# Graph message passing on one core: scalar features copied from memory instead of spread by TensorE, half products on GpSimd, and a rewritten node stage

## The chip, the cores and the metric

The kernel runs on one core of one Trainium2 chip. Its engines are TensorE (PE, with its weight loads as PEld), VectorE (DVE), ScalarE (ACT), GpSimd (POOL) and the sequencer SyncE (SP), which here only issues transfers. The metric is the device time of one launch in microseconds, smaller is better.

## What is computed

There are 50,000 nodes with 160 features (64 scalars `x0`, and 32 vectors `x1` of 3 components) and 25,000 edges. Cut to its core, the reference is:

```
xj0, xj1 = split(x[dst])                       # features at one end of the edge
m0 = (xj0*d)@wm000/sqrt(96) + (xj1 . r)@wm110/sqrt(288) + xj0@lm0/8        # 64 scalars
m1 = ((xj0@wm011) x r + (xj1*d)@wm101)/sqrt(96) + xj1@lm1/sqrt(32)         # 32 vectors
agg = segment_sum(merge(m0, m1), src, num_segments=N)
a0, a1 = split(agg);  x0, x1 = split(x)
u0 = (einsum('eu,ev,uvw->ew', x0, a0, wu000)
      + einsum('euk,evk,uvw->ew', x1, a1, wu110)/sqrt(3)) / sqrt(5120)
u1 = (einsum('eu,evk,uvw->ewk', x0, a1, wu011)
      + einsum('euk,ev,uvw->ewk', x1, a0, wu101)) / 64
out = layernorm(2*x + merge(u0 + x0@lu0/8, u1 + x1@lu1/sqrt(32)))
```

The update `u` is linear in the aggregate, so the kernel computes it edge by edge and adds the results up per node.

## The kernel before

The edges are cut into 49 tiles of 512 (T). For each tile the features of both ends are fetched by indirect transfers (L333, L335), the messages `a0` (64 scalars, doubled to 128 rows) and `a1` (vectors) are made, and the bilinear update is done in S = 8 steps. `acc0` and `acc1` are two PSUM banks that collect the update of one tile.

One step s of the loop consists of these parts (names as in the code):

- `fill_a` (L798), two halves: PE spreads 8 scalars `x0` with 0/1 selector weights over 128 rows into PSUM; DVE multiplies each half by `a0` (L690, L695) into `PA`.
- `fill_b` (L807): PE spreads 4 vectors `x1`, one bank for each component; DVE multiplies by `a1` (L703) into `PB`. POOL adds the three components for two steps at once (`add_components`, L388 and L390) into `QB`.
- `fill_z` (L812, L813): PE multiplies weights with `a0` and `x0`; DVE multiplies the two banks by the vectors (L711, 3072 elements per row) into `ZZ`.
- `contract_a` (L821), `sums` (L842, with L848 for `QB`) and once a tile `contract_b` (L830): PE contracts `PA`, `ZZ` and `QB` into `acc0` and `acc1`.

PE runs one step behind DVE: while DVE makes the products of step s, PE contracts those of step s-1. The order is written out by hand, and each engine waits on semaphores that count (`filled`, `made`). PSUM: three banks `low`, two banks `high`, one `spare` bank, `acc0`, `acc1`.

Between the parts PE works off the *pieces* of the neighbouring tiles, in the order of the table `AUX_AT` (L71): `xt`, `sx0` to `sx4`, `ft0` to `ft4` (transposes), `xr`, `a0`, `a1` for the next tile, and `ul`, `ud` for the one before. Each goes to the spare bank or to the third low bank, and ACT copies it out (`evac`, L500, and `evac_vector`, L506). `a0` ends in `RX`; `xr` and `a1` are copied to 32 rows of `RX` and spread to 96 more by three transfers from ACT's queue (`replicate`, L513). The `sx` pieces carry x in three bf16 parts, scalars in `sx0` and `sx1`, vectors in the other three.

POOL also splits x (L347, L351), makes the edge features (L364 to L368), marks repeated targets within a tile (`mark_prior`, L397; ACT does the rest in `repeats`) and issues four scatter-adds a tile into `acc` in memory (L378), each waiting for the one before. SP zeroes `acc` at the start with 49 transfers of 640 KB (L270), while tiles 0 and 1 run.

After the last tile comes the node stage, 49 node tiles of 1024 rows: PE forms `2x + x@lu` (L977, L980), DVE adds the aggregate (L737, L739) and makes statistics and scale (L743 to L765), ACT takes the root (L634) and normalizes (L641), and the result is stored (L648). x and `acc` are loaded through rings of four buffers.

Of the kernel before, what the change touches and what calls it, by code (L numbers as in the profile page):

```python
# [36 lines left out]
def chunk_u(c):  # L37

    s, i = divmod(c, 4)
    return 32 * (s // 4) + 8 * i + 2 * (s % 4) + np.arange(2)  # L40


def selectors():
    row = np.arange(128)[:, None]
    m = np.arange(128)[None, :]
    live, r, tile = row % 32 < 24, row % 8, row // 32
    parts = [live & (r == 2 * n + m // 64) for n in range(4)]
    parts += [live & (r == 4 * n + m // 32) for n in range(2)]
# [22 lines left out]
AUX_AT = {(0, 1): ["xt"],  # L71
# [6 lines left out]
IN_LOW = [a for (s, point), names in AUX_AT.items() if point == 2 for a in names]  # L78
NEEDS = {"xr": "sx4", "a1": "ft2", "a0": "ft4",
         "ud0": "ul0", "ud1": "ul1"}  # L80
ORDER = [a for at in sorted(AUX_AT) for a in AUX_AT[at]]
# [3 lines left out]
NFRONT = len(FRONT)  # L85


class Pos:


    def __init__(self, before, order):
        self.before = before
        self.order = order
        self.at = {a: n for n, a in enumerate(order)}

# [3 lines left out]
    def bank_free(self, name):  # L99


        same = [n + 1 for a, n in self.at.items() if n < self.at[name] and (a in IN_LOW) == (name in IN_LOW)]
# [4 lines left out]
def prologue_pos():  # L107
    return Pos(0, FRONT)
# [7 lines left out]
def tail_pos():  # L116
    return Pos((TILES - 1) * NAUX + (2 * NFRONT - NAUX) + len(BACK), BACK)


def build(nc, x, xT, xQ, idx, srcT, attr, wm, w000, w110, wt, wl, c_sel, c_eyeb, c_eye, c_fold, c_place, c_sum,  # L120
# [4 lines left out]
    with ctx:  # L125
# [38 lines left out]
        arena = sb("arena", [128, 36, T])  # L164
        PA = arena[:, 0:8, :].rearrange("p (g i) e -> p g i e", g=2)
        PB = arena[:, 8:20, :].rearrange("p (g k) e -> p g k e", g=4)
        QB = arena[:, 20:24, :].rearrange("p (g i) e -> p g i e", g=2)
        ZZ = arena[:, 24:36, :].rearrange("p (g n) e -> p g n e", g=2)
# [12 lines left out]
        one = sb("one", [P, 1])  # L181
        sidx = sb("sidx", [P, J], i32)

        sizes = (TN, TN // JQ, JN * C, JN * C)
        starts = [NB * sum(sizes[:n]) for n in range(4)]
        xa, xb, ya, yo = (flat_arena[:, o:o + NB * w].rearrange("p (b f) -> p b f", b=NB)
                          for o, w in zip(starts, sizes))
        tail_arena = flat_arena[:, starts[3] + NB * sizes[3]:]
        stats, mv, ve, sd, r0, hv, rs, nb = (
            tail_arena[:, o * NB * JN:(o + w) * NB * JN].rearrange("p (b j w) -> p b j w", b=NB, w=w)  # L190
            for o, w in ((0, 6), (6, 2), (8, 1), (9, 1), (10, 1), (11, 1), (12, 1), (13, 1)))
        ve, sd, r0, hv, rs, nb = (a[:, :, :, 0] for a in (ve, sd, r0, hv, rs, nb))

        psum = ctx.enter_context(nc.psum_tensor("banks", [128, 8, 512], f32))
        low, high = psum[:, 0:3, :], psum[:, 3:5, :]
        spare, acc0, acc1 = psum[:, 5, :], psum[:, 6, :], psum[:, 7, :]

        def bank_of(name):

            return low[:, 2, :] if name in IN_LOW else spare  # L200
# [16 lines left out]
        filled, made = sem("filled"), sem("made")  # L217
# [9 lines left out]
        nx_in = [sem(f"nx_in{b}") for b in range(NB)]  # L227
# [4 lines left out]
        n_step, n_rs0, n_rs = sem("n_step"), sem("n_rs0"), sem("n_rs")  # L232
# [6 lines left out]
        def op_after(t, s, o):  # L239

            return t * NV + (OPS * s + o + 1)
# [4 lines left out]
        def _(sp):  # L246
# [816 lines left out]
```

## Time and profile before

| | |
|---|---|
| Time, three runs | 3472.26, 3473.87, 3474.41 us (median 3473.87) |
| Profiled execution | 3478.95 us, of which the span is 3477.0 us |
| Busy share of the span | DVE 90%, PE 89%, POOL 58%, ACT 33% |
| Mean granted TensorE clock | 0.96 |
| Moved by transfers | 254.42 MB, mean 73 GB/s |

The profile lists busy time by engine, by 40 slices of the span, and by line of the code. Busy time of PE counts pipelined matmuls side by side; the start-to-start spacing in the timeline says what one costs in a stream. A row's bracket `[0.41 <-issue]` is the idle time of the engine just before it and what ended that. Times within the span start at its first instruction.

### The profile page before, as it was taken

To read this page: it belongs to the slowest core of one execution; us is meant where nothing else is said; L and a number is where in the kernel's file an instruction comes from. 1 tells how busy PE (TensorE), PEld (TensorE's weight loads), DVE (VectorE), ACT (ScalarE), POOL (GpSimd) and SP (SyncE) were. 2 spreads that over 40 slices of the span, in tenths; PEclk is the share of its full clock that TensorE was granted. 3 is DMA by queue.
4 is the path that set the end of the run, shared out by engine and by line. 5 is a ranking of instruction groups with operands and counts; after the bars stand their busy time and mean duration, and the time that the engine had idled before them with its cause. 6 is when DMAs were issued, how large, how long until landed. Compare 5 with 4: busy or idle time off the path is not lost.

```text
span 3477.0 us, 62068 instructions
## 1 busy us (share of the span) xinstructions
PE 3092.6 (89%) x21805; PEld 1124.9 (32%) x21805; DVE 3130.1 (90%) x2797; ACT 1161.4 (33%) x2855; POOL 2002.1 (58%) x1329
## 2 busy tenths in 40 slices
PE   5899999999999999999999999999999999995655
PEld 1223333233233332332323323323233233323554
DVE  4889999999999999999999999999999999995998
ACT  3223333233332332333323323333233233322666
POOL 5566666657666666666666666666666666642000
PEclk9999999999999999999999999999999999997786
DMA  5821211212212122122121221221212212114998
GB/s 191 287 42 32 50 36 40 43 32 44 39 34 52 32 42 41 32 44 40 33 52 32 41 42 32 45 40 36 47 32 42 41 32 46 40 22 130 345 345 296
DMA packets 124692, 254.42 MB, mean 73 GB/s; under 512 B 19568, under 2 KB 83056, under 8 KB 124336
## 3 DMA queue, kind: packets, MB, share of 16 engines
q10 hardware_dynamic: 21168, 89.94, 9.9%
q1 hardware_dynamic: 56256, 112.64, 9.6%
q0 software_dynamic: 47040, 48.21, 8.7%
q8 instruction: 216, 3.54, 0.4%
q14 instruction: 12, 0.10, 0.0%
HBM read 112.62 MB, written 80.28 MB: 55 GB/s over the span
## 4 chain that ended last, share of the span: by engine, by line
PE 68%; DVE 16%; issue 8%; ACT 3%; ACTq 2%; DMA 2%; SPq 1%; POOL 1%; DVEq 0%; POOLq 0%
PE banks L842 18%; PE banks L821 17%; PE banks L812 11%; PE banks L798 5%; DVE arena L711 3%; PE banks L883 3%; PE banks L807 3%; DVE arena L743 3%; DVE arena L695 2%; DVE arena L703 2%; PE banks L898 2%; DVE arena L690 2%; ACTq L513 2%; PE banks L889 1%; PE banks L893 1%
## 5 line engine op out<-in xcount | busy, mean ns | idle before, releaser
L711 DVE TENSOR_TENSOR arena<-banks,RX 128x3072 f32<-128x3072 f32 x392 | 1314.2, 3353 | 68.8 <-PE banks L813 62.6
L821 PE MATMUL banks<-arena,W 128*32 128x512 f32 x6272 | 902.0, 601 | 0.0
L842 PE MATMUL banks<-arena,sum 128*32 128x512 f32 x4704 | 769.2, 610 | 2.0 <-POOL arena L390 1.1
L703 DVE TENSOR_TENSOR arena<-banks,RX 128x1536 f32<-128x1536 f32 x392 | 686.3, 1751 | 56.1 <-PE banks L807 48.6
L388 POOL TENSOR_TENSOR arena<-arena 128x1024 f32<-128x1024 f32 x196 | 469.7, 2396 | 357.0 <-DVE arena L703 356.6
L690 DVE TENSOR_TENSOR arena<-banks,RX 128x1024 f32<-128x1024 f32 x392 | 476.7, 1216 | 94.7 <-PE banks L798 94.7
L848 PE MATMUL banks<-arena,W 128*32 128x512 f32 x1176 | 561.3, 600 | 0.0
L695 DVE TENSOR_TENSOR arena<-banks,RX 128x1024 f32<-128x1024 f32 x392 | 476.9, 1216 | 57.0 <-PE banks L807 37.5
L812 PE MATMUL banks<-RX,WT 64*128 64x512 f32 x784 | 465.0, 674 | 29.7 <-DVE arena L695 23.3
L390 POOL TENSOR_TENSOR arena<-arena 128x1024 f32<-128x1024 f32 x196 | 463.3, 2364 | 15.4
L813 PE MATMUL banks<-XT,WT 64*128 64x512 f32 x784 | 465.0, 674 | 0.0
L378 POOL DMA_INDIRECT acc<-UL,sidx x196 | 315.5, 1610 | 215.1 <-DMA acc<-UL,sidx 135.4
L798 PE MATMUL banks<-ST,sel 32*128 32x512 bf16 x1568 | 303.7, 386 | 66.2 <-DVE arena L711 33.5
L842 PEld LDWEIGHTS banks<-arena,sum 128*32 128x32 f32 x4704 | 158.7, 111 | 569.3 <-issue 455.8
L821 PEld LDWEIGHTS banks<-arena,W 128*32 128x32 f32 x6272 | 181.8, 109 | 350.3 <-issue 339.4
L500 ACT ACTIVATE FT<-banks 128x512 f32<-128x512 f32 (+1 forms) x245 | 140.2, 592 | 436.7 <-PE banks L883 433.5
L397 POOL TENSOR_TENSOR prior<-same,earlier 128x512 f32<-128x512 f32 x49 | 63.2, 1291 | 380.5 <-ACT same L552 380.5
L500 ACT ACTIVATE ST<-banks 128x512 bf16<-128x512 f32 x245 | 139.8, 591 | 358.9 <-PE banks L878 358.9
L977 PE MATMUL banks<-WL,arena 128*128 128x128 f32 x784 | 141.5, 355 | 120.5 <-DMA arena<-xQ_dram 104.0
L333 POOL DMA_INDIRECT G<-x_dram,icur x196 | 193.5, 987 | 93.3 <-issue 83.8
L807 PE MATMUL banks<-ST,sel 32*128 32x512 bf16 x1176 | 164.4, 387 | 81.0 <-ACT UL L500 53.0
L798 PEld LDWEIGHTS banks<-ST,sel 32*128 32x128 bf16 x1568 | 73.5, 91 | 491.1 <-issue 351.6
(83 smaller groups left out, 3563.3 us busy)
## 6 DMA issues: line engine op xcount, KB each, us to landing
RX<-RX ACTq DMA_DIRECT2D x294, 192.0 KB, 3.3
acc<-zeros SPq DMA_DIRECT2D x49, 640.0 KB
arena<-acc SPq DMA_DIRECT2D x49, 640.0 KB, 5.5
out_dram<-arena ACTq DMA_DIRECT2D x49, 640.0 KB, 5.8
arena<-xT_dram SPq DMA_DIRECT2D x49, 512.0 KB, 6.0
rows<-srcT_dram SPq DMA_DIRECT2D x49, 256.0 KB, 3.1
arena<-xQ_dram SPq DMA_DIRECT2D x49, 128.0 KB, 6.1
G<-x_dram,icur POOLq DMA_INDIRECT x196
```

The costliest lines, as they stand in the source:

```text
L388: pool.tensor_tensor(q, PB[:, g:g + 2, 0, :], PB[:, g:g + 2, 1, :], ALU.add).then_inc(q_half, 1)
L390: pool.tensor_tensor(q, q, PB[:, g:g + 2, 2, :], ALU.add).then_inc(q_made, 1)
L690: dve.tensor_tensor(PA[:, h, 0:2, :], low[:, 0:2, 0:T], a0, ALU.mult).then_inc(made, 1)
L695: dve.tensor_tensor(PA[:, h, 2:4, :], high[:, 0:2, 0:T], a0, ALU.mult).then_inc(made, 1)
L703: dve.tensor_tensor(PB[:, s % 4, :, :], low[:, 0:3, 0:T], RX[:, par, 4:7, :], ALU.mult).then_inc(made, 1)
L711: dve.tensor_tensor(ZZ[:, h, :, :].rearrange("p (n k) e -> p n k e", n=2), high[:, 0:2, 0:T].rearrange("p n (k e) -> p n k e", k=1) .to_br ...
L798: last = pe.matmul(banks[:, q, 0:T], sel[r, SEL2 + s % 4, :], ST[r, par, s // 4, :], start=True, stop=True)
L812: pe.matmul(high[:, 0, 0:T], WT[0:64, s, :], RX[0:64, par, 0, :], start=True, stop=True)
L813: pe.matmul(high[:, 1, 0:T], WT[64:128, s, :], XT[64:128, par, :], start=True, stop=True).then_inc(filled, 1)
L821: last = pe.matmul(acc0[32 * q:32 * q + 32, 0:T], W000[:, 4 * s + i, o:o + 32], PA[:, s % 2, i, :], start=(s == 0 and half == 0), stop=False)
L842: last = pe.matmul(acc1[32 * k:32 * k + 32, 0:T], sum4[:, 28 - 4 * s:60 - 4 * s], ZZ[:, s % 2, 3 * n + k, :], start=(s == 0 and n == 0), s ...
L848: last = pe.matmul((acc1, acc0)[n][96:128, 0:T], W110[:, c, 32 * n:32 * n + 32], QB[:, (c // 2) % 2, c % 2, :], start=(c == 0 and n == 0), ...
```

## The change

- **Scalars by transfer.** `fill_a`, `sx3` and `sx4` go. PE's piece `xt` (x0 transposed) is stored to a small table `xs` in memory (`keep_x0`), and for each step two transfers copy 4 rows each of it, spread to 64 partitions, straight into `PA` (`copy_x0`): 8 KB to each of 128 partitions, 1 MB a step. `PA` grows from 2 to 4 buffers; the copy for step s+4 is issued when the contraction of step s is done.
- **a0 kept in PSUM.** `a0` gets a bank of its own, and DVE multiplies the copied scalars in place by that bank (`scalars`, 2048 elements per row). For s = 0, 1, 3, 5 DVE does half of it and POOL the other half (`share`), reading `a0` from `RX`. The piece `a0` of the next tile therefore waits until the last `scalars` of this tile is done.
- **Own banks.** Vector spreading goes through two banks in 12 pairs a tile (`fill_p`, `vectors`), `fill_z` through two of its own, and each has its own semaphores. `contract_a` is one block of 8 matmuls.
- **Queues.** The three `RX` transfers for `xr` and `a1` move from ACT to SP. The zeroing of `acc` moves from SP to ACT: 36 transfers between the 12 evacuations ahead of the first tile, 13 more in tile 0.
- **Node stage.** Written out without loops; x has 21 buffers in memory that is free by then, 7 of them filled during the last tile and 14 at its end; of the scale computation DVE keeps only the reciprocal, POOL does the rest (`node_scale`). Marking of repeats is done one tile earlier.

```diff
+SHARED = (0, 1, 3, 5)
...
+            def keep_x0(t, par, pos):
+
+                sp.wait_ge(aux_evac, pos.after("xt"))
+                sp.dma_start(xs[F0 * (1 - par):F0 * (1 - par) + F0, :], XT[64:128, 1 - par, :]).then_inc(xs_in, 16)
+
+            def copy_x0(t, s, par):
+
+                for h in range(2):
+                    u = F0 * par + 8 * s + 4 * h
+                    sp.dma_start(PA[64 * h:64 * h + 64, s % 4, :, :].rearrange("p i e -> p (i e)"),
+                                 xs[u:u + 4, :].rearrange("(a i) e -> a (i e)", a=1).to_broadcast((64, 4 * T))
+                                 ).then_inc(pa_in[s % 4], 16)
...
+                for s in range(S):
+                    if s < 4 or front:
+                        sp.wait_ge(a_used, t * S + (s + 1))
+                    if s < 4:
+                        copy_x0(t, s + 4, par)
+                    elif front:
+                        copy_x0(t + 1, s - 4, 1 - par)
+                        if s == 4:
+                            replicate(1, 1 - par, pos, "xr", x1_in)
+                        elif s == 5:
+                            replicate(4, 1 - par, pos, "a1", a1_in)
...
+            def share(t, s, par):
+
+                pool.wait_ge(pa_in[s % 4], pa_landed(t, s))
+                if s == SHARED[0]:
+                    pool.wait_ge(aux_evac, a0_after(t))
+                half = PA[:, s % 4, 2:4, :]
+                pool.tensor_tensor(half, RX[:, par, 0:1, :].to_broadcast((128, 2, T)), half, ALU.mult).then_inc(ps_made, 1)
...
+            for a, name in enumerate(FRONT):
                 piece(name, 0, 1, pro)
...
+                for n in range(3):
+                    zero(3 * a + n)
...
+                def scalars(s):
+                    b, n = s % 4, 2 if s in SHARED else 4
+                    if s == 0:
+                        dve.wait_ge(aux_evac, a0_after(t))
+                    dve.wait_ge(pa_in[b], pa_landed(t, s))
+                    dve.tensor_tensor(PA[:, b, 0:n, :], a0_bank[:, :, 0:T].to_broadcast((128, n, T)), PA[:, b, 0:n, :],
+                                      ALU.mult).then_inc(pa_made, 1)
...
+                for m in range(S // 2):
+                    vectors(3 * m)
+                    scalars(2 * m)
+                    vectors(3 * m + 1)
+                    both_t(2 * m)
+                    vectors(3 * m + 2)
+                    scalars(2 * m + 1)
+                    both_t(2 * m + 1)
...
+                elif name == "a0" and not (isinstance(t, int) and t < 0):
+
+                    pe.wait_ge(pa_made, t * S + S)
...
+                for m in range(S // 2):
+                    s = 2 * m
+                    if m == 0 and back:
                         pe.wait_ge(aux_evac, pos.before)
...
                     fill_z(t, s, par, fresh)
...
+                    pieces(m, 0)
+                    fill_p(t, 3 * m + 1, par, fresh)
+                    if m or back:
+                        u, v = (t, s - 1) if m else (t - 1, S - 1)
+                        contract_a(u, v)
+                        sums(u, v)
+                        if m == 0:
+                            contract_b(u, S // 2 - 1)
+                    pieces(m, 1)
+                    fill_p(t, 3 * m + 2, par, fresh)
+                    pieces(m, 2)
+                    fill_z(t, s + 1, par, fresh)
+                    pieces(m, 3)
+                    if m < S // 2 - 1:
+                        fill_p(t, 3 * m + 3, par, fresh)
+                    elif front:
+                        pe.wait_ge(aux_evac, pos.after("sx2"))
+                        fill_p(t + 1, 0, 1 - par, False)
+                    if m == 0 and back:
                         pe.wait_ge(acc_evac, t * 2)
...
+                    contract_a(t, s, front)
+                    sums(t, s)
+                    pieces(m, 4)
```

How the instructions move, at three places. On DVE, one step of the loop before (L690 and L695 are the scalar products, L703 the vectors, L711 the product with both banks of `fill_z`):

```order
L690 TENSOR_TENSOR arena<-banks,RX 128x1024
L694 REGISTER_ALU
L695 TENSOR_TENSOR arena<-banks,RX 128x1024
L702 REGISTER_ALU
L703 TENSOR_TENSOR arena<-banks,RX 128x1536
L710 REGISTER_ALU
L711 TENSOR_TENSOR arena<-banks,RX 128x3072
```

And on DVE one pair of steps of the change, s = 2 (all four scalar blocks) and s = 3 (two of four); L760 is `scalars`, L774 `vectors`, L783 `both_t`:

```order
L774 TENSOR_TENSOR arena<-banks,RX 128x1024
L760 TENSOR_TENSOR arena<-banks,arena 128x2048
L773 REGISTER_ALU
L774 TENSOR_TENSOR arena<-banks,RX 128x2x512
L782 REGISTER_ALU
L783 TENSOR_TENSOR arena<-banks,RX 128x3072
L773 REGISTER_ALU
L774 TENSOR_TENSOR arena<-banks,RX 128x1024
L760 TENSOR_TENSOR arena<-banks,arena 128x1024
L782 REGISTER_ALU
L783 TENSOR_TENSOR arena<-banks,RX 128x3072
```

Two steps had eight products and have seven; the vectors of two steps go in three products of 1024, and half of the scalar product of step 3 has left DVE.

On PE, around the piece `a0` (L889, L890) before, in step 6: it stands between the two halves of `fill_a` (L798), and only the bank wait (L872) is ahead of it:

```order
L821 MATMUL banks<-arena,W 32x512 x4
L790 REGISTER_ALU
L798 MATMUL banks<-ST,sel 128x512 x2
L872 REGISTER_ALU
L889 MATMUL banks<-FT,WM 128x512
L890 MATMUL banks<-FT,WM 128x512
L790 REGISTER_ALU
L798 MATMUL banks<-ST,sel 128x512 x2
```

In the change `a0` (L957, L958) comes after the last `fill_z` of the tile (L870, L871), with the wait for the last scalar product (L936) ahead of it; behind it stand the first pair of the next tile (L863) and the contraction of step 6 (L885, L907, L913):

```order
L870 MATMUL banks<-RX,weights 128x512
L871 MATMUL banks<-XT,weights 128x512
L936 REGISTER_ALU
L940 REGISTER_ALU
L957 MATMUL banks<-front,weights 128x512
L958 MATMUL banks<-front,weights 128x512
L858 REGISTER_ALU
L863 MATMUL banks<-ST,sel 128x512 x2
L885 MATMUL banks<-arena,weights 32x512 x8
L907 MATMUL banks<-arena,sum 32x512 x3
L913 MATMUL banks<-arena,weights 32x512
```

`a0` has moved from step 6 to behind the last `fill_z` of the tile, and the next tile's first pair and the contraction of step 6 stand behind its wait.

On POOL, the stretch from the second scatter (L378) to the third addition in a tile before:

```order
L333 DMA G<-x_dram,icur 128x160
L335 DMA XI<-x_dram,icur 128x160
L376 REGISTER_ALU
L378 DMA acc<-UL,sidx 50176x160
L385 REGISTER_ALU
L387 REGISTER_ALU
L388 TENSOR_TENSOR arena<-arena 128x1024
L389 REGISTER_ALU
L390 TENSOR_TENSOR arena<-arena 128x1024
```

And in the change, where L436 is the scatter, L445 `share` (here s = 5), L455 and L457 the addition:

```order
L436 DMA acc<-UL,sidx 50176x160
L391 DMA front<-x_dram,icur 128x160
L393 DMA front<-x_dram,icur 128x160
L441 REGISTER_ALU
L445 TENSOR_TENSOR arena<-RX,arena 128x1024
L452 REGISTER_ALU
L454 REGISTER_ALU
L455 TENSOR_TENSOR arena<-arena 128x1024
L456 REGISTER_ALU
L457 TENSOR_TENSOR arena<-arena 128x1024
```

Scatters stood in twos and now stand apart, with a half product and an addition between.

## Rows read from the trace of the kernel before

**Rows 1.** One line's instructions: L711, durations, first and last start.

```profile
L711 DVE TENSOR_TENSOR arena<-banks,RX x392: 3344/3357/3359, 52.6 to 3146.9; 128x3072 f32<-128x3072 f32 x196
```

**Rows 2.** Busy time by stretch: engines, then granted clock, transfer share, GB/s.

```profile
1500.00:2140.00 640.00, 601.67 (x4311) 197.48 (x4303) 595.11 (x325) 200.34 (x493) 414.47 (x275) 0.99 0.21 40
1504.00:1512.00 8.00, 6.38 (x51) 1.43 (x43) 8.00 (x6) 0.84 (x2) 6.83 (x4) 1.00 0.48 88
1512.00:1520.00 8.00, 7.84 (x44) 2.01 (x40) 6.09 (x4) 1.18 (x2) 2.25 (x2) 0.79 0.00 0
1520.00:1528.00 8.00, 7.19 (x56) 2.79 (x56) 7.82 (x6) 5.23 (x14) 4.23 (x3) 1.00 0.10 35
1568.00:1576.00 8.00, 6.38 (x51) 1.42 (x43) 8.00 (x6) 0.84 (x2) 7.03 (x4) 1.00 0.48 86
3240.00:3300.00 60.00, 36.25 (x200) 34.14 (x200) 54.97 (x270) 37.59 (x95) 0.00 (x0) 0.74 0.96 342
```

**Rows 3.** Timeline of DVE in the loop: start, duration, engine, line, operation.

```profile
1604.20 1.22 DVE L690 TENSOR_TENSOR arena<-banks,RX 128x1024 f32<-128x1024 f32 x1
1605.33 1.21 DVE L695 TENSOR_TENSOR arena<-banks,RX 128x1024 f32<-128x1024 f32 x1
...
1608.12 3.35 DVE L711 TENSOR_TENSOR arena<-banks,RX 128x3072 f32<-128x3072 f32 x1
1611.39 1.21 DVE L690 TENSOR_TENSOR arena<-banks,RX 128x1024 f32<-128x1024 f32 x1
```

**Rows 4.** Timeline of PE in the loop.

```profile
1560.98 0.69 PE L812 MATMUL banks<-RX,WT 64*128 64x512 f32 x1
...
1562.04 0.63 PE L842 MATMUL banks<-arena,sum 128*32 128x512 f32 x3
...
1563.78 1.04 PE L821 MATMUL banks<-arena,W 128*32 128x512 f32 x8
1564.75 0.39 PE L798 MATMUL banks<-ST,sel 32*128 32x512 bf16 x2
1565.07 1.13 PE L889 MATMUL banks<-FT,WM 128*128 128x512 f32 x2
...
1566.99 0.39 PE L798 MATMUL banks<-ST,sel 32*128 32x512 bf16 x2
...
1581.02 0.66 PE L875 MATMUL banks<-eye,XI 128*128 128x128 f32 x4
```

**Rows 5.** Groups by line: busy us, mean ns, idle before and its releasers.

```profile
L798 PE MATMUL banks<-ST,sel 32*128 32x512 bf16 x1568 | 303.7, 386 | 66.2 <-DVE arena L711 33.5 <-DVE arena L690 22.4 <-issue 8.9
L878 PE MATMUL banks<-eyeb,SX 128*128 128x128 bf16 x980 | 89.7, 223 | 26.1 <-ACT XT L500 16.5 <-POOL SX L351 7.5 <-ACT ST L500 1.4
L388 POOL TENSOR_TENSOR arena<-arena 128x1024 f32<-128x1024 f32 x196 | 469.7, 2396 | 357.0 <-DVE arena L703 356.6
L378 POOL DMA_INDIRECT acc<-UL,sidx x196 | 315.5, 1610 | 215.1 <-DMA acc<-UL,sidx 135.4 <-issue 59.3 <-ACT UL L500 7.9
L333 POOL DMA_INDIRECT G<-x_dram,icur x196 | 193.5, 987 | 93.3 <-issue 83.8 <-ACT FT L500 2.9 <-POOL icur L321 2.7
```

**Rows 6.** Timeline of POOL behind the last tile: the second of four scatters.

```profile
3172.04 1.56 POOL L378 DMA_INDIRECT acc<-UL,sidx  x1 [2.78 <-DMA acc<-UL,sidx]
```

**Rows 7.** Timeline of the start: first evacuation, first product, zeroing on SP's queue.

```profile
23.98 0.59 ACT L500 ACTIVATE XT<-banks 64x512 f32<-64x512 f32 x1
...
47.89 1.22 DVE L690 TENSOR_TENSOR arena<-banks,RX 128x1024 f32<-128x1024 f32 x1 [46.67 <-PE banks L798]
...
56.18 19.90 SPq L270 DMA_DIRECT2D acc<-zeros  x14
```

**Rows 8.** Timeline of DVE in the node stage, one node tile.

```profile
3283.57 1.23 DVE L737 TENSOR_TENSOR arena<-banks,arena 128x1024 f32<-128x1024 f32 x1
...
3287.21 0.64 DVE L748 BATCH_NORM_AGGREGATE arena<-arena 128x2 f32<-128x6 f32 x8
...
3289.17 1.23 DVE L737 TENSOR_TENSOR arena<-banks,arena 128x1024 f32<-128x1024 f32 x1
```

More of the change, by code:

```diff
@@ L85, with __init__ @@
 NFRONT = len(FRONT)
+Z_BANK, P_BANK, SPARE_BANK, A0_BANK = 0, 2, 4, 5
 class Pos:
-    def __init__(self, before, order):
+    def __init__(self, before, order, banks=(SPARE_BANK,)):
         self.before = before
@@ L94, in __init__ @@
         self.at = {a: n for n, a in enumerate(order)}
+        self.bank = {a: A0_BANK if a == "a0" else banks[n % len(banks)] for n, a in enumerate(order)}
     def after(self, name):
@@ L181, in build @@
         one = sb("one", [P, 1])
+        eps = sb("eps", [P, 1])
         sidx = sb("sidx", [P, J], i32)
[L184 to L191, printed above, removed]
@@ L194, in build @@
+        late += [weights[:, n * XW:(n + 1) * XW] for n in range(3)]
+        xslots = early + late
+        NXS = len(xslots)
         psum = ctx.enter_context(nc.psum_tensor("banks", [128, 8, 512], f32))
[L195 to L200, printed above, removed]
+        z_banks, p_banks = psum[:, Z_BANK:Z_BANK + 2, :], psum[:, P_BANK:P_BANK + 2, :]
@@ new lines, in copy_x0, with replicate @@
+            def copy_x0(t, s, par):
[4 more added lines that the diff above has]
+                                 ).then_inc(pa_in[s % 4], 16)
+            def replicate(first, other, pos, name, done):
+                sp.wait_ge(aux_evac, pos.after(name))
+                for w in range(1, 4):
+                    sp.dma_start(RX[32 * w:32 * w + 32, other, first:first + 3, :], RX[0:32, other, first:first + 3, :]
+                                 ).then_inc(done, 16)
@@ new lines, in _ @@
+            load_rows(0, first=True)
+            pro = prologue_pos()
+            keep_x0(-1, 1, pro)
+            sp.wait_ge(xs_in, 16)
+            for s in range(4):
+                copy_x0(0, s, 0)
+            replicate(1, 0, pro, "xr", x1_in)
+            replicate(4, 0, pro, "a1", a1_in)
+            body(0, 0, True)
+            with sp.Fori(0, (TILES - 3) // 2) as i:
+                body(2 * i + 1, 1, True)
+                body(2 * i + 2, 0, True)
+            body(TILES - 2, 1, True)
@@ L413, in body @@
                     features(f, pos)
+                if back:
+                    scatter(b, 0, pos, first)
+                share(t, 3, par)
                 add_components(t, 1, fresh)
@@ L816, in contract_a, with fill_p @@
-            def contract_a(t, s, half):
-                pe.wait_ge(made, op_after(t, s, half))
-                for q in range(4):
-                    i = 2 * half + q // 2
-                    o = 32 * (q % 2)
-                    last = pe.matmul(acc0[32 * q:32 * q + 32, 0:T], W000[:, 4 * s + i, o:o + 32], PA[:, s % 2, i, :],
-                                     start=(s == 0 and half == 0), stop=False)
+            def fill_p(t, n, par, fresh):
+                if not (fresh and n == 0):
+                    pe.wait_ge(p_made, t * NP + n)
+                s, r = 2 * (n // 3), n % 3
+                for q, (v, k) in enumerate((((s, 1), (s, 2)), ((s, 0), (s + 1, 2)), ((s + 1, 0), (s + 1, 1)))[r]):
+                    i = (v // 2 + k) % 4
+                    rows = slice(32 * i, 32 * i + 32)
+                    last = pe.matmul(p_banks[:, q, 0:T], sel[rows, SEL4 + v % 2, :], ST[rows, par, k, :],
+                                     start=True, stop=True)
+                last.then_inc(p_filled, 1)
@@ L931, in body @@
-                    if s == 1:
-                        contract_a(u, v, 0)
-                    if lagging:
-                        contract_a(u, v, 1)
-                    if s == 0 and back:
-                        contract_b(u, S // 2 - 1)
-                    if s + 1 < S:
-                        fill_a(t, s + 1, 0, par, fresh)
-                    elif front:
-                        pe.wait_ge(aux_evac, pos.after("sx4"))
-                        fill_a(t + 1, 0, 0, 1 - par, False)
-                    pieces(s, 1)
@@ L952, in _ @@
             pe.wait_ge(aux_evac, NFRONT)
[L953 removed]
+            fill_p(0, 0, 0, True)
             body(0, 0, False, True)
```

511 lines of the change are left out of this document (242 added, 269 removed), and 9 rows, old and new, of the table AUX_AT.

## The prediction, made before the changed kernel ran

> **What bounds the kernel now.** I read the busy time by stretch first, then the timelines of DVE and PE inside one tile, then the groups by line, and last the start and the node stage. The tile loop runs from the first product at 47.9 to the end of the last L711 at 3146.9 + 3.4 [rows 1, 7]: 3102 us for 49 tiles, 63.3 us each. In its middle PE is busy 601.67 and DVE 595.11 of 640 us [rows 2], 59.5 and 58.9 us a tile: the reader is to see that neither has room to spare. Where DVE does not wait, a step takes 1611.39 - 1604.20 = 7.19 us [rows 3], 57.5 a tile; the other 5.8 us are waits for PE, which in turn waits for DVE to free its banks. POOL is at 414.47 of 640, 41.0 us a tile [rows 2]. In the node stage the transfers are busy 0.96 of the time at 342 GB/s [rows 2], and DVE goes from tile to tile in 5.60 us [rows 8].
>
> **The change part by part.** *PE, per tile.* `fill_a` goes: 303.7 / 49 = 6.2 us, and two of five `sx` pieces, 89.7 x 2/5 / 49 = 0.7 [rows 5]. Twelve vector pairs take the place of eight triples; a pair occupies 1565.07 - 1564.75 = 0.32 us [rows 4], so about 1.3 more. 59.5 - 6.2 - 0.7 + 1.3 = 53.9 us.
>
> *DVE, per tile.* 1024 elements cost 1.13 us start to start and 3072 cost 3.27 [rows 3], so 1.07 for each further 1024 and 2.20 for 2048. The change has 12 `vectors` (13.6), 4 half and 4 full `scalars` (4.5 and 8.8) and 8 `both_t` (26.2): 53.1 us instead of 57.5. That `scalars` reads PSUM and SBUF as the products before do is why I use their rate.
>
> Both engines now want about 53.5 us, so the waits between them decide. PE's blocks, by spacing [rows 4]: `fill_z` 1.06, `sums` 1.74, `contract_a` 2 x 0.97, so contraction and sums 3.68, `a0` 1.92, `contract_b` 1.0 (half a `contract_a`); for a piece I take `xt`'s duration, 0.66. In an inner pair, the first half: DVE does 1.13 + 2.20 + 1.13 + 3.27 = 7.73 us from one `both_t` to its next need of a pair, PE does 1.06 + 0.32 + 3.68 + 0.32 = 5.4 and two pieces, 6.7, which fits. Second half: DVE 1.13 + 1.13 + 3.27 = 5.53, PE 1.06 + 0.32 + 3.68 = 5.1 and two pieces, 6.4, which is 0.9 over; the next first half gives most of it back. I take 0.5 us a pair, 1.5 for three. The tile end is worse, and this is the wait that the change adds: `a0` may not start before the last scalar product. From there PE does `a0` 1.92, pair 0.32, contraction of step 6 3.68, `fill_z` 1.06, `xt` 0.66, pair 0.32 = 7.9 us, while DVE needs only 3.27 + 1.13 + 1.13 = 5.5 until it wants that pair: 2.4 us of waiting. Then PE has contraction, `contract_b` and a pair, 5.0, against DVE's 4.4: 0.6 more. Queued behind the waiting `a0` is the whole contraction of step 6. Sum: 53.1 + 1.5 + 3.0 = 57.6 us.
>
> *POOL, per tile.* Four half products at L388's 2.40 us [rows 5] bring 41.0 to 50.6; two smaller operations shrink, which I leave out. POOL works in order, and ahead of scatters it waits 215.1 / 49 = 4.4 us [rows 5]: 55.0 of 57.6. `share` and the additions feed `contract_a` and `sums`, so POOL's delays reach PE. The cost beyond 57.6 lies between nothing and those 4.4 us once more; I take 1.9, and so 59.5 us a tile.
>
> *Copies.* 8 steps x 1.05 MB = 8.4 MB a tile. No row shows a transfer to 64 partitions. The load of the edge rows, spread from memory to 128 partitions, ran at 35 GB/s with a share of 0.10, that is 350 GB/s of transfer time; the RX copies to 32 partitions at 86 / 0.48 = 179 [rows 2]. So 24 to 47 us of transfer time beside the present 0.21 x 63.3 = 13.3 [rows 2]; I take 40, nearer the RX row. Total 53, under 59.5: hidden, because each copy is issued about four steps ahead of its product and lasts at most 5.9 us. At 47 the cover is gone: 60.2 us a tile.
>
> By the Trainium skill (SBUF — State Buffer, Door 1: The DMA port swizzle) partitions 0 to 63 reach only as many ports as 0 to 31, and two transfers to the two halves serialize; it gives 196 GB/s. By that the copies take 43 us, the sum stays, and rival 3 below gains. The trace's 179 for 32 partitions agrees; no run here shows 64 yet.
>
> *RX copies on SP's queue.* Those of `a1` stand behind the copies for steps 0 and 1 of the next tile and are issued about 10 us before the first vector product. The rest of one copy (3.0 to 5.9 us) and their own 3.3 (0.59 MB at 179) end in time, or within the 2.4 us in which PE is late anyway: nothing.
>
> *Start.* ACT issues 33 zeroing transfers ahead of its last evacuation. SP issued 14 in 19.90 us, 1.42 each [rows 7], and at 342 GB/s one lasts 1.92. If they hide the present evacuation chain (47.89 - 23.98 = 23.9): 23.98 + 47 = 71, 23 us later than now. If nothing overlaps, at 1.92: 111, 63 later. I take 92, +44 us. Now the zeroing lies beside tiles 0 and 1.
>
> *Node stage.* DVE keeps 3287.21 + 0.64 - 3283.57 = 4.3 us [rows 8] and a reciprocal, 4.5. 21 of 49 x tiles are loaded before; 28 x 1.97 + 21 x 1.31 MB = 82.6 MB, 241 us at 342 GB/s, against 49 x 5.60 = 274. With four `acc` buffers and x loads that crowd into tiles 4 to 31, between -10 and -33; I take -22, and -3 for marking repeats earlier.
>
> *Sum,* against the profiled execution: 49 x (59.5 - 63.3) = -187, start +44, end -25: span 3477 - 168 = 3309, with the 1.95 us around it 3311. The median of the runs shown lies 5.1 below the profiled execution: 3306, I say 3305.
>
> **The rivals.**
>
> *1. The waits fit better (3180).* POOL hides in its slack and zeroing hides the evacuations: 57.4 us a tile, -289, +23, -30. For it: POOL idles 357 us ahead of L388 for DVE alone [rows 5]. Against it: 96% of POOL in order.
>
> *2. POOL becomes the bound (3405).* 55.0 us, the 4.4 again and 2.1 for waiting at `ud0` and for `a0`: 61.5 us a tile, -88, +44, -25.
> The Trainium skill (GPSIMD Engine Reference, Engine selection) speaks for this: it advises against two-input elementwise work on GpSimd, about twice as slow as VectorE. The trace has 2.40 against 1.13 us for 1024 elements.
>
> *3. Scatters queue behind copies (3655, slower).* Each scatter waits for the landing of the one before, 1.56 + 2.78 = 4.3 us on quiet queues [rows 6]. Between scatters POOL now has a half product, an addition of two operations and a gather (2.4 + 4.8 + 2.7 = 9.9 us, twice) and two gathers (5.4); a gather is two issues like L333, with the idle time ahead of them about 1.35 each [rows 5]. With the transfers 90% busy a landing may take far longer: at 12.5 us the waits are 2.6 + 2.6 + 7.1 = 12.3, on 50.6 + 1.6 (what POOL waits ahead of scatters for other things, (215.1 - 135.4) / 49) + 2.1 as in rival 2: 66.6 us a tile, +162, +44, -25. It ends slower than before from 63.3 - 19/49 = 62.9 us a tile, a landing of about 11.3 us. Against it: no landing in the trace is near that.
> The Trainium skill (DMA: Bandwidth & Descriptors, Queues, rings and completion order) says that an engine changes queues only after a whole packet of the other, so a scatter among 8 KB pieces waits; no run here shows by how much.
>
> *4. The clock (3500).* A stretch with PE busy 6.38 of 8 us was followed by one at 0.79 granted [rows 2], partly the lower level of 1.2 GHz instead of 2.4. PE is busy 91% instead of 94% of a tile. If the mean fell from 0.99 to 0.92, PE would need 4 us more a tile: 63.5, +10, +44, -25.
>
> That the relief doesn't reach PE at all is excluded: the 32 matmuls of `fill_a` in each tile are gone.
>
> **How the numbers follow.** Forecast 0.50 (3230 to 3340), rival 1 0.17, rival 2 0.16, rival 3 0.11, rival 4 0.06. A measurement of this kernel tells about 0.2%, 7 us. Faster: the forecast, rivals 1 and 2 and a little of 4, 0.85. Slower: rival 3 and most of 4, 0.13. Same: 0.02. The range from 3170 to 3450 holds the forecast, rival 2 and half of rival 1.
>
> **What would show it.** DVE's products 53 us a tile, spaced 1.13, 2.20 and 3.27; a period of 59.5; a DVE wait of about 2.4 us for the second pair of each tile and 0.6 behind it, PE waiting for the last L760 ahead of L957; POOL over 50 us a tile; the transfer share near 0.9 (0.6 if the copies run at 350); first product near 92; node tiles near 5 us. It is wrong if DVE waits for copies (L760 behind transfers), if scatters wait over 5 us, if the period is under 57 or over 62, or if the first product comes before 70.

## The result, and the profile of the changed kernel

The changed kernel takes 3434.72 us (median of 6 runs, 3427.72 to 3453.74) against 3473.66 for the kernel before: a ratio of 0.9893, 95% interval 0.9868 to 0.9919. It is faster by 1.1%, where I had forecast 4.9%. The time lies in my range of 3170 to 3450, but not within the 3230 to 3340 that I gave the forecast itself, which is 130 us too low. The profiled execution has a span of 3425.9 us, 117 more than the 3309 of my sum.

First, three lines' instructions over the whole run: durations in ns (least, median, most), first and last start.

```profile
L774 DVE TENSOR_TENSOR arena<-banks,RX x588: 1210/1223/1226, 101.2 to 3115.0; 128x1024 f32<-128x1024 f32 x196
...
L783 DVE TENSOR_TENSOR arena<-banks,RX x392: 3344/3347/3359, 105.8 to 3118.4; 128x3072 f32<-128x3072 f32 x196
...
L464 POOL TENSOR_TENSOR prior<-same,earlier x49: 1305/1854/1874, 156.1 to 3117.3; 128x512 f32<-128x512 f32 x49
```

The first product starts at 101.2 instead of 47.9 [rows 7], the last L783 ends at 3118.4 + 3.35 = 3121.8. So the start costs 53 us (forecast 44), the loop has (3121.8 - 101.2) / 49 = 61.6 us a tile (forecast 59.5; before 63.3), and behind the loop 304.1 us are left where there were 3477.0 - 3150.3 = 326.7: 22.6 less (forecast 25). Against my sum that is 9 us more at the start, 2.14 x 49 = 105 more in the loop and 2 more behind it, 116 of the 117: nearly the whole error is the tile's length.

L464, the marking of repeats, comes once a tile and serves as a clock. From the second to the 47th mark, over 45 tiles, the mean is 61.8 us, but they vary from 59.5 to 65.4. The busy time by stretch corresponds to [rows 2]; the second and third rows are two tiles that follow each other, the columns after the length are PE, weight loads, DVE, ACT and POOL, then the granted clock, the transfers' share and GB/s.

```profile
1500.00:2140.00 640.00, 575.86 (x4001) 196.73 (x3993) 561.52 (x293) 199.43 (x489) 512.04 (x325) 0.98 0.81 179
1404.30:1469.00 64.70, 57.81 (x383) 19.77 (x384) 53.25 (x28) 19.05 (x47) 49.24 (x33) 0.92 0.76 168
1469.00:1528.50 59.50, 53.09 (x381) 18.16 (x381) 52.57 (x28) 19.05 (x47) 49.22 (x33) 1.00 0.80 179
3200.00:3260.00 60.00, 38.28 (x229) 35.78 (x227) 47.37 (x220) 41.72 (x102) 15.80 (x82) 0.80 1.00 373
```

Of 640 us, PE now works 576 and DVE 562: both have room and yet the tile takes 61.8 us. The two tiles do the same work and differ by 5.2 us; one had a lower clock. Taking the 45 tiles this way, 25 have the full clock (0.985 or more) and a mean of 60.6 us, 20 have less (0.95 on the mean) and 63.4 us. The clock that the longer of the two tiles lost, 0.08 x 64.7 = 5.2 us, is as much as its extra length. The last row is the node stage: the transfers are at 1.00, so it is bound by them now, not by VectorE.

Who waited, all tiles together, as total us, times, longest us. First GpSimd, then VectorE, then TensorE.

```profile
POOL acc L436 <- DMA acc<-UL,sidx: 203.4, 43, 6.8
...
POOL acc L436 <- ACT UL L591: 158.3, 48, 8.0
```

```profile
DVE arena L774 <- PE banks L863: 382.1, 237, 98.8
...
DVE arena L774 <- DMA RX<-RX: 67.2, 48, 3.2
```

```profile
PE banks L957 <- DVE arena L760: 73.2, 48, 1.5
PE banks L894 <- POOL arena L457: 56.9, 45, 2.4
PE banks L946 <- POOL SX L409: 55.7, 47, 3.4
```

GpSimd waits for the landing of a scatter and for the evacuation of `ud`; VectorE for TensorE; TensorE, at `contract_b` (L894) and at the `sx` piece (L946), for GpSimd.

The groups by line (busy us, mean ns, idle before) show the products of scalar features (L760) without any wait for their copies, and GpSimd's half products (L445).

```profile
L760 DVE TENSOR_TENSOR arena<-banks,arena 128x1024 f32<-128x1024 f32 (+1 forms) x392 | 684.6, 1747 | 0.0
...
L445 POOL TENSOR_TENSOR arena<-RX,arena 128x1024 f32<-128x1024 f32 x196 | 493.2, 2527 | 0.7
```

The chain of waits shows how these close a ring; this is one tile of it (start, us, what), the one from 1469.0 to 1528.5.

```profile
1468.99 1.85 POOL prior L464
1470.84 2.35 POOL arena L455
...
1473.26 2.35 POOL arena L457
1475.61 0.88 POOL front L405
...
1477.12 0.93 POOL SX L409
...
1478.17 0.39 PE banks L946 x4
...
1490.72 0.76 PE banks L969 x4
1491.49 0.45 ACT UL L591
...
1492.77 0.35 POOL acc L436
...
1512.05 2.33 POOL arena L455
...
1517.01 9.60 DMA acc<-UL,sidx
...
1527.43 0.08 POOL acc L436
```

Read it from the end: the fourth scatter (1527.43) could not go before the third (1517.01) had landed, 9.6 us later. Marking and the fourth addition stand behind it in GpSimd's program, TensorE's `contract_b` and `sx0` stand behind the addition, `ud0` (L969) stands behind these on TensorE, and the next tile's first scatter (1492.77), with all that GpSimd has queued behind it, waits for `ud0`. Neither engine is full; each waits a while for the other, once per tile.

What the clock does about it is seen in stretches of the longer tile.

```profile
1404.00:1410.00 6.00, 4.66 (x36) 1.43 (x34) 4.56 (x3) 2.39 (x11) 5.92 (x4) 1.00 1.01 217
1410.00:1414.00 4.00, 2.33 (x14) 0.60 (x14) 1.08 (x1) 1.61 (x3) 3.37 (x4) 0.71 0.95 225
1414.00:1418.00 4.00, 4.00 (x14) 2.44 (x12) 3.09 (x3) 0.60 (x1) 4.00 (x3) 0.50 0.05 17
1418.00:1422.00 4.00, 4.00 (x20) 0.95 (x22) 4.00 (x3) 1.84 (x6) 3.92 (x3) 0.51 0.00 0
1422.00:1426.00 4.00, 4.00 (x28) 1.72 (x21) 0.87 (x1) 0.00 (x0) 4.00 (x4) 1.00 0.68 147
```

TensorE idles at the two waits for GpSimd (from 1408.7 to 1411.0 and ahead of 1413.5). From about 1411.7, within the second stretch, the granted clock is 0.50, that is 1.2 GHz, for 10 us; over the tiles that lose it, it stays there for 3 to 10 us. In the next tile PE was busy only 2.22 of 4 us at the same place, with waits of 1.5 and 1.1 us, and kept 1.00. Over the 45 tiles a longer first wait does not tell which lose the clock: one kept it behind 1.77 us, another lost it behind 0.98.

### The profile page after: what moved, and what is told of

It reads as the page before. It is cut to its first block, busy times and chain, and to the rows that moved or that the text cites. A ratio compares the mean times of both kernels' runs of the same rounds, so it can differ in the third digit from the quotient of the medians.

```text
span 3425.9 us, 56340 instructions
## 1 busy us (share of the span) xinstructions
PE 2890.2 (84%) x19845; PEld 1086.8 (32%) x19845; DVE 2843.0 (83%) x2310; ACT 1123.4 (33%) x2757; POOL 2477.9 (72%) x1866
## 4 chain that ended last, share of the span: by engine, by line
POOL 31%; issue 25%; PE 22%; DMA 15%; ACTq 3%; ACT 2%; DVE 1%; POOLq 1%; SPq 0%; DVEq 0%
DMA acc<-UL,sidx 14%; POOL arena L455 9%; POOL arena L445 7%; PE banks L885 6%; PE banks L907 5%; PE banks L870 4%; ACTq L602 3%; PE banks L966 3%; POOL prior L464 2%; POOL front L393 2%; POOL front L391 2%; POOL arena L457 2%; POOL acc L436 2%; POOL front L405 1%; POOL SX L409 1%
## 5 line engine op out<-in xcount | busy, mean ns | idle before, releaser
L783 DVE TENSOR_TENSOR arena<-banks,RX 128x3072 f32<-128x3072 f32 x392 | 1312.4, 3348 | 30.5 <-PE banks L871 30.5
L774 DVE TENSOR_TENSOR arena<-banks,RX 128x1024 f32<-128x1024 f32 x588 | 716.9, 1219 | 456.1 <-PE banks L863 382.1
L885 PE MATMUL banks<-arena,weights 128*32 128x512 f32 x6272 | 771.8, 611 | 0.0
L907 PE MATMUL banks<-arena,sum 128*32 128x512 f32 x4704 | 746.3, 594 | 27.8 <-POOL arena L457 25.5
L760 DVE TENSOR_TENSOR arena<-banks,arena 128x1024 f32<-128x1024 f32 (+1 forms) x392 | 684.6, 1747 | 0.0
L436 POOL DMA_INDIRECT acc<-UL,sidx x196 | 316.8, 1616 | 430.9 <-DMA acc<-UL,sidx 203.4
L913 PE MATMUL banks<-arena,weights 128*32 128x512 f32 x1176 | 554.9, 594 | 0.0
L455 POOL TENSOR_TENSOR arena<-arena 128x1024 f32<-128x1024 f32 x196 | 521.6, 2661 | 17.0 <-DVE arena L774 16.8
L445 POOL TENSOR_TENSOR arena<-RX,arena 128x1024 f32<-128x1024 f32 x196 | 493.2, 2527 | 0.7
L457 POOL TENSOR_TENSOR arena<-arena 128x1024 f32<-128x1024 f32 x196 | 465.4, 2375 | 15.4
L870 PE MATMUL banks<-RX,weights 64*128 64x512 f32 x784 | 460.6, 669 | 5.2 <-DVE arena L783 5.1
L871 PE MATMUL banks<-XT,weights 64*128 64x512 f32 x784 | 460.6, 669 | 0.0
L907 PEld LDWEIGHTS banks<-arena,sum 128*32 128x32 f32 x4704 | 192.5, 110 | 527.5 <-issue 526.0
L885 PEld LDWEIGHTS banks<-arena,weights 128*32 128x32 f32 x6272 | 166.0, 111 | 338.2 <-issue 327.3
L391 POOL DMA_INDIRECT front<-x_dram,icur x196 | 194.0, 990 | 106.2 <-issue 103.4
L863 PE MATMUL banks<-ST,sel 32*128 32x512 bf16 x1176 | 232.2, 392 | 2.9 <-DVE arena L774 1.5
L393 POOL DMA_INDIRECT front<-x_dram,icur x196 | 187.3, 956 | 60.8 <-issue 60.5
L597 ACT ACTIVATE RX<-banks 32x512 f32<-32x512 f32 x294 | 172.9, 588 | 105.2 <-PE banks L961 70.6
```

The lines of the kernel that those rows point to most:

```text
L436: pool.indirect_dma_start(acc, bass.IndirectOffsetOnAxis(ap=sidx[:, j:j + 1], axis=0), UL[:, j, :], None, compute_op=ALU.add).then_inc(sca ...
L445: pool.tensor_tensor(half, RX[:, par, 0:1, :].to_broadcast((128, 2, T)), half, ALU.mult).then_inc(ps_made, 1)
L455: pool.tensor_tensor(q, part[:, :, 0, :], part[:, :, 1, :], ALU.add).then_inc(q_half, 1)
L457: pool.tensor_tensor(q, q, part[:, :, 2, :], ALU.add).then_inc(q_made, 1)
L760: dve.tensor_tensor(PA[:, b, 0:n, :], a0_bank[:, :, 0:T].to_broadcast((128, n, T)), PA[:, b, 0:n, :], ALU.mult).then_inc(pa_made, 1)
L774: dve.tensor_tensor(out, p_banks[:, :, 0:T], by, ALU.mult).then_inc(p_made, 1)
```

## The experiments

Theory: the ring through GpSimd sets the tile. Rivals: GpSimd's bare work, the transfers, or VectorE with TensorE. All ratios are to the kernel before, with their 95% intervals; the changed kernel's is 0.9893.

**e1: the fourth addition ahead of the last scatter.**

```
-    if back: scatter(b, 3, pos)
     mark_prior(t)
     add_components(t, 3, fresh)
+    if back: scatter(b, 3, pos)
```

> The marking of repeats and the fourth addition are issued ahead of the tile's last scatter, not behind it. Theory (loop): in the changed kernel the fourth scatter waits 3.7 to 4.9 us for the third's landing, addition 4 stands behind that wait on GpSimd, TensorE's contract_b and sx0 stand behind the addition, and ud0, and with it the next tile's first scatter, stands behind TensorE: a ring through two engines of 61.8 us. The wait is then covered by 6.5 us of additions and marking, so the ring loses 3.7 to 4.9 us and VectorE's own 57.6 us per tile is next: 57.6 to 58.5 us per tile, 3240 to 3290 us. Rival (GpSimd's bare work of about 51 us and its issue gaps is the bound): the work stays the same, but the wait goes, same result only if the wait is GpSimd's, else no change: 3400 to 3435. Rival (the transfers, at a share of 0.81, slow everything alike): no change, 3420 to 3440.

3261.42 us, ratio 0.9396 (0.938 to 0.9412): 5% faster than the changed kernel, by moving one issue. Busy time by stretch, then GpSimd's waits:

```profile
1500.00:2140.00 640.00, 596.79 (x4256) 204.93 (x4253) 592.08 (x310) 210.19 (x520) 545.36 (x343) 1.00 0.85 189
```

```profile
POOL acc L436 <- ACT UL L591: 190.4, 48, 8.3
...
POOL acc L436 <- DMA acc<-UL,sidx: 19.1, 3, 6.7
```

The wait for landings is gone (203.4 to 19.1) and the transfers' share is higher than before, 0.85. The tile is 58.1 us, and 44 of 45 tiles keep the full clock. Split by the tiles' clock, 60.6 - 58.1 = 2.5 of the 3.7 us gained per tile are the ring and 1.2 are the clock; no run changed the clock alone, so the split is a reading of the traces.

**e2: three half products on GpSimd.**

```
-SHARED = (0, 1, 3, 5)
+SHARED = (0, 1, 3)
```

and without `share(t, 5, par)` in GpSimd's body.

> GpSimd makes three half products per tile, not four; VectorE makes the whole product of step 5 (1.13 to 2.20 us). Loop theory: the half product of step 5 lies in the ring, so the tile loses 2.4 us: 59.4 us per tile, about 3320 us. If VectorE or TensorE sets the tile: 1.07 us more per tile, about 3485 us. If the transfers set it: no change, 3425 to 3440.

3255.17, ratio 0.9374 (0.9356 to 0.9391). More work for VectorE, and 5% faster: VectorE was not the bound. The gain is larger than the theory's 2.4 us a tile: 35 tiles at the full clock have 57.5 (3.1 less), and only 10 instead of 20 have a lower one. The theory had missed one thing, that the wait for landings goes here too (203.4 to 37.0):

```profile
POOL acc L436 <- DMA acc<-UL,sidx: 37.0, 7, 7.9
```

The third scatter lands 5.5 us after its issue instead of 10.5 (medians, from the updates of the scatters' semaphore). So e2 opens the ring at the same place as e1, only by another way. Why it lands sooner is read from the queues under e6.

**e6: half of the copies.** The copies for steps 4 to 7 are not issued; those products are made on what steps 0 to 3 left, and wait for the contraction of four steps before instead. The main line of the edit:

```
-    if s < 4: copy_x0(t, s + 4, par)
```

> Steps 4 to 7 of a tile get no copies: their products are made in place on what steps 0 to 3 left (their values are not the reference's); half of the copies' 8.4 MB per tile goes. Loop theory: only the landing of the scatters gets shorter, by 1 to 2 us (before, with few transfers, the longest wait on a landing was 2.8 us, now 3.7 to 4.9): 59.5 to 60.8 us per tile, 3335 to 3390 us. Rival (transfers slow everything): VectorE's 57.6 us per tile, about 3240 us. Rival (GpSimd's bare work): no change, 3420 to 3440 us.

3418.74, ratio 0.985 (0.9834 to 0.9867): the volume of the transfers does not set the tile.

```profile
1500.00:2140.00 640.00, 577.01 (x4016) 198.47 (x4008) 558.89 (x293) 199.25 (x496) 514.95 (x324) 0.98 0.50 110
```

```profile
POOL acc L433 <- DMA acc<-UL,sidx: 188.1, 43, 7.0
```

With a share of 0.50 instead of 0.81 the tile is 61.3 us (this execution took 3395.98, 23 us less than the median, so at the median it is nearer 61.8), and the wait for landings is 188 us instead of 203. The shorter landing that I expected did not come. That does not clear the copies, though: the ones left out belong to the first half of a tile, and those that run beside the third scatter, for the next tile's first steps, are still there. These are the queues' packets in the 6 us behind the issue of a third scatter, first in the changed kernel (1517.01:1523), then in e6 (1488.73:1494.73), then in e2 (1546.51:1552.5). q1 carries the copies, q0 the scatters and gathers of GpSimd.

```profile
q1 hardware_dynamic: 230, 1.35, 104.9%
```

```profile
q1 hardware_dynamic: 228, 1.34, 105.7%
```

```profile
q1 hardware_dynamic: 248, 1.31, 97.3%
q0 software_dynamic: 144, 0.08, 10.4%
```

In the first two, q1 is full and q0 moves nothing for 6 us; in e2 the 0.08 MB of a scatter (128 rows of 640 bytes) get through. The same four gathers stand right behind the third scatter in all three, so they alone do not make the landing long. What differs is the order: in the changed kernel and e6 the two copies of a step are issued together with that scatter, 0.4 us ahead of its start and 0.2 behind it; in e2 they come 1.9 us behind it. It is so in the other traces: with four half products the copies come together with the third scatter, and its median landing is 9.9 to 11.1 us; with three (e2, c2, b2, b4) they come 1.8 to 1.9 us behind it, and the landing is 5.5 to 6.1. No run moved these copies alone, so that they hold up the scatter is read from the traces and not tested.

The run also prices a copy. The queue that carries them, in the changed kernel and here (packets, MB, share of the span):

```profile
q1 hardware_dynamic: 111136, 555.73, 68.7%
```

```profile
q1 hardware_dynamic: 79776, 350.18, 41.9%
```

205.6 MB fewer take 0.687 x 3425.9 - 0.419 x 3394.0 = 932 us less: 221 GB/s, 38 us a tile.

**e4: the copies of `a1` on ScalarE's queue, as before the change.**

```
     evac_vector(4, other, pos, name, aux)
+    act.wait_ge(aux_evac, pos.after(name))
+    for w in range(1, 4):
+        act.dma_start(RX[32*w:32*w+32, other, 4:7, :], RX[0:32, other, 4:7, :]).then_inc(a1_in, 16)
```

> The six... three copies of a1 within RX go out on ScalarE's queue right behind the evacuation, as before the change, not on SP's behind the scalar copies. In the changed kernel VectorE waits 1.25 to 1.4 us per tile for them (67 us in all). Theory (the ring through GpSimd sets the tile): VectorE has slack in it, so next to nothing comes of it: 0 to 0.6 us per tile, 3400 to 3435 us. Rival (VectorE sets the tile): 67 us less, 3370 us.

3518.81, ratio 1.015 (1.0118 to 1.0182): slower than all, and a miss for both theories.

```profile
1500.00:2140.00 640.00, 571.68 (x3886) 195.32 (x3884) 540.92 (x283) 192.89 (x481) 496.48 (x314) 0.95 0.78 172
```

```profile
DVE arena L775 <- DMA RX<-RX: 66.5, 48, 3.3
```

The wait for `a1`'s copies is the same on either queue, so the queue was not its cause. Tiles at the full clock take 61.1, 0.5 more; but only 12 of 45 have it, the other 33 take 64.6. Of the 89 us more (by the ratios), the full-clock tiles' 0.5 makes 25; the rest goes with the lower clock. TensorE's wait for the fourth addition is longer here (90.9 us in all instead of 56.9) and so is GpSimd's for landings (225.9); which of these is the cause, the runs do not show.

**c1: e1 and e4 together.**

> The fourth addition ahead of the last scatter and a1's copies on ScalarE's queue, together. With the ring opened the tile is 57.95 us, VectorE 53.6 us of it busy; the wait of 1.3 us for a1's copies now lies on a path with little slack. If VectorE and TensorE set the tile: 56.6 us, about 3200 us. If GpSimd's ring (its wait for ud0 is still 4 us per tile) sets it: no change from 3261 us.

3263.66, ratio 0.941 (0.9394 to 0.9426), the same as e1: with the ring opened, the queue of these copies costs nothing and the clock holds in 44 of 45 tiles. VectorE still waits 69.0 us for them.

**c2: c1 with three half products.**

> As the run before it, with three half products on GpSimd instead of four as well. GpSimd's ring loses 2.4 us more, VectorE gets 1.07 us more work. If VectorE and TensorE set the tile at 56.6 us: 57.7 us, about 3250 us, slower than the run before it. If GpSimd's ring still sets it: 55.5 to 56.5 us, 3140 to 3190 us.

3256.76, ratio 0.9389 (0.9373 to 0.9404). e1 and e2 don't add up: they open the same ring at the same wait. Neither of the times that I expected came: with 1.07 us more work for VectorE the time is no longer than c1's (the intervals overlap), and GpSimd's ring gives no 3140 to 3190 either. The tiles at the full clock take 57.5 us, 0.7 less than in c1, but only 33 of 45 have it.

**e3: all zeroing in tile 0.**

```
-    for n in range(3): zero(3 * a + n)                            # behind each piece of the start
-    if zeroing and m < 2: ...
+    if zeroing:
+        for n in range(5 * m + point, NT, 20): zero(n)
```

> All 49 zeroing transfers are issued during tile 0, none among the evacuations of the start. If the zeroings cost the start its time (my step: 33 of them ahead of the last evacuation): first product near 50 us, not 101. What the end gains depends on the first scatter, which waits for all zeroings: 31.4 MB at 345 GB/s take 91 us from about 25 us on, beside the copies, so that they end at 150 to 175 as now, and the first scatter, at about 50+60+25 = 135, waits 15 to 40 us: 3400 to 3425 us. If the copies and not the zeroings held the start: first product at 80 to 100, 3425 to 3440 us.

3419.38, ratio 0.9849 (0.9832 to 0.9866). First, the changed kernel's start: ACT's queue holds three zeroings for 24.8 us, and an evacuation waits behind them.

```profile
31.98 24.82 ACTq L602 DMA_DIRECT2D acc<-zeros  x3
56.84 0.60 ACT L591 ACTIVATE front<-banks 128x512 f32<-128x512 f32 x1 [24.29 <-issue]
```

In e3 the first product starts at 55.5, and then VectorE waits in the midst of tile 0; its timeline and the stretches:

```profile
55.50 1.23 DVE L772 TENSOR_TENSOR arena<-banks,RX 128x1024 f32<-128x1024 f32 x1 [53.19 <-DMA RX<-RX]
...
99.70 1.22 DVE L772 TENSOR_TENSOR arena<-banks,RX 128x1024 f32<-128x1024 f32 x1 [14.82 <-PE banks L861]
```

```profile
20.00:40.00 20.00, 11.70 (x51) 6.23 (x51) 0.00 (x0) 10.75 (x21) 13.04 (x14) 1.00 0.70 152
...
80.00:100.00 20.00, 3.79 (x26) 1.08 (x22) 5.18 (x4) 1.43 (x3) 8.40 (x7) 0.63 1.04 336
```

The start is 46 us earlier and 15 are kept: zeroing and copies fill the transfer engines up to 180 us, wherever the zeroing stands.

**c3: c1 with e3.**

> As c1 (addition first, a1 on ScalarE's queue), with all zeroings issued in tile 0 as in e3. The start's gain of 15 us should add to c1's time, whatever that is, since the transfers of the first 180 us set the start in both: c1's time less 10 to 20 us.

3255.88, ratio 0.9386 (0.937 to 0.9402): by the ratios 8 us less than c1, hardly more than the intervals leave open, and short of the 10 to 20 that I expected.

**b3: e1 with 10 zeroings ahead of everything and 39 in tile 0.**

> e1 with 10 zeroings issued ahead of everything else on ScalarE and 39 in tile 0. Theory (the start is bound by its transfers: in e3 their share was above 1.0 from 40 to 180 us, but 0.64 to 0.70 ahead of 40): the early zeroings use what was idle, (0.36+0.30) x 20 = 13 us, so about 15 to 20 us less than e1's 3261: 3240 to 3250 us. Rival (they hold up the gathers and weights of the first tile by as much): 3255 to 3270 us.

3251.40, ratio 0.9373 (0.9357 to 0.9388): by the ratios 8 us less than e1, with intervals that just overlap. The early zeroings did hold up the first tile (its first product is at 67.2, in e3 at 55.5), but what was idle is used.

**b1: e1 with the second pair of gathers behind the third addition.**

```
     if back: scatter(b, 1, pos)
-    if gathers: gather(1)
     share(t, 5, par)
     add_components(t, 2, fresh)
+    if gathers: gather(1)
```

> e1 (fourth addition ahead of the last scatter) with the second pair of gathers behind the third addition, not ahead of it. In e1 GpSimd still waits 3.7 us per tile for ud0, and TensorE waits for the ends of additions 2 and 3 (0.16 and 0.41 us in one tile) at its sums. If the ring through GpSimd still sets the tile there, the 2.6 us of the two gathers leave the stretch ahead of the third addition and TensorE's waits on it go: 0.6 us per tile or more, 3200 to 3235 us. Rival (TensorE's own 54 us and the small gaps between its instructions are the bound by now): no change from 3261 us.

3238.52, ratio 0.9331 (0.9315 to 0.9347): the fastest, 6.7% under the kernel before and 5.7% under the changed one. The tile is 57.8 us (43 tiles at the full clock, 57.7). In this stretch TensorE and VectorE are busy over 93%:

```profile
1500.00:2140.00 640.00, 599.13 (x4279) 206.75 (x4281) 595.67 (x312) 210.78 (x528) 550.63 (x347) 1.00 0.86 191
```

**b2: b1 with three half products; b4: b2 with b3's zeroing.**

> b1 with three half products on GpSimd. Ring: at least as fast as b1, 3190 to 3235. VectorE and TensorE set the tile: VectorE's 1.07 us more show in part, 3255 to 3290.

> All of it: fourth addition ahead of the last scatter, three half products, later gathers, early zeroings. b2's time less what b3 gains on e1: 3180 to 3250 us if both theories hold, 3255 or more if neither does.

b2: 3261.23, ratio 0.9405 (0.9387 to 0.9423); b4: 3248.93, ratio 0.9369 (0.9347 to 0.9391). Once GpSimd is out of the way the fourth half product is worth having: b2 is 26 us slower than b1 by the ratios, about 0.5 us a tile of VectorE's 1.07 (in the two traces the tiles differ by 0.3). Against both expectations, neither b2 nor b4 is faster than b1. b4 is 12 us under b2, near what b3 gained on e1, with intervals that overlap a little.

## Why the prediction was off, step by step

- **The failed step: "The cost beyond 57.6 lies between nothing and those 4.4 us once more; I take 1.9".** It was 4.2: 3.0 at the full clock and, by the split above, 1.2 by the clock. I added GpSimd's waits to GpSimd's work and compared the sum, 55.0, with the 57.6 of the other two, as if they ran side by side. They run in a ring: the landing wait delays the addition, the addition delays TensorE, and TensorE delays `ud0`, for which GpSimd then waits. My rivals 2 and 4 hold the two parts. Rival 2 gave 61.5 us a tile and 3405 with just these waits (4.4 and `ud0`), at a chance of 0.16; its name is misleading, as GpSimd is busy 512 of 640 us. Rival 4's clock fell in 20 of 45 tiles. Of my signs of being wrong, the scatters' waits came: GpSimd idles 430.9 us ahead of L436, 8.8 a tile, where I had drawn the line at 5.
- **PE 53.9, DVE 53.1, and 57.6 with their waits:** the work is right, the waits are right in size, but by luck. With the ring opened (e1), PE and DVE are busy 596.8 and 592.1 of 640 us, 54.2 and 53.8 per tile of 58.1; the waits are 4.3, forecast 4.5. They stand elsewhere than I said: in one tile of e1 VectorE's are 0.8, 0.6, 1.3, 1.1 and 0.3 us and none is 2.4, and `a0` waits 1.5 us for the last L760 (73.2 / 48).
- **POOL 50.6:** right, 512.04 / 640 x 61.8 = 49.5.
- **Copies, 40 us of transfer time, hidden:** right, 38 (e6), and L760 never waits. The Trainium skill (SBUF — State Buffer, Door 1: The DMA port swizzle) gives 196 GB/s for 64 partitions at 1 MiB. The 221 here, at half that size, lie above it and above the 179 of 32 partitions in [rows 2], but far below the 350 of 128.
- **`a1`'s copies, nothing:** VectorE does wait for them, 1.4 us a tile, which I had excluded. Moving them to ScalarE's queue leaves the wait as it is (e4, c1), so what it costs is not shown.
- **Rival 3:** the traces bear its reason out, but for the third scatter of a tile alone. That one lands 10.5 us after its issue while the copies fill q1, the first and second after 3.6 and 4.1 (medians). Counted as the rival does, from the issue of one scatter to that of the next, which the chain gives as 1527.43 - 1517.01, the third takes 10.4 here and 11.5 on the median. That is near its threshold of 11.3, but the threshold was wrong: the 1.6 us of the scatter's own issue stand in the landing and in POOL's 50.6, once too often per wait, and without them it is 12.8.
- **Start, +44:** +53. The reason was half right: the zeroing does stand ahead of the evacuations, but moving it keeps only 15 us (e3), since zeroing and copies together fill the transfer engines. The 1.42 us per zeroing of my lower bound came from the first 14 issues; all 49 in the kernel before take 1.89 each:

```profile
56.18 92.67 SPq L270 DMA_DIRECT2D acc<-zeros  x49
```

- **Node stage, -25:** -22.6, right. The bound that I named, the transfers, is reached: 373 GB/s at a share of 1.00 where I had 342.

## What to carry to other kernels

When two engines feed each other, work out the ring and not the fuller engine: follow one wait through every instruction queued behind it until it comes back, and add it up along that way. On an engine that works in order, issue what others wait for ahead of what must wait itself; here that one move was worth 5%, more than the whole change. A short wait of TensorE can cost twice, once as idle time and once as a lower clock behind it. An average share of the transfers says little of one moment: e6 halved the average and left the 6 us that mattered as full as before.

## What was not expected of the hardware

- Much the same idle time at the same place in a tile (3.0 us in one of the two tiles shown, 2.6 in the other) was followed by a granted clock of 0.50 for 3 to 10 us in some tiles and by none in others. Less than the full clock had 20 of 45 tiles in the changed kernel, 33 in e4 and 1 in e1.
- Two copies issued together with a scatter instead of 1.9 us behind it go with a landing of 10.5 us instead of 5.5 (medians of the changed kernel and e2), the transfers being full in both. In the changed kernel the first scatter of a tile lands after 3.6.
- ScalarE's queue took up to 24.8 us to issue three transfers while the transfer engines were full (share 1.04 from 32 to 57 us), and ScalarE's own work stood still behind them.
